# Two half-width products in place of two zero-padded full-width ones, in the scan of a memory layer

### Which function is being tuned?

```python
def _mlp(params, z):
    W0, W1, P0, P1 = params
    h = z @ W0 + z @ P0
    h = jax.nn.silu(h)
    return h @ W1 + h @ P1

def step(carry, xs):
    cp, cm = carry
    k_t, v_t, q_t, a_t, th_t, e_t = xs
    g = jax.vmap(jax.grad(loss_fn))(cp, k_t, v_t)
    s = lambda c: c[:, :, None]
    nm = jax.tree_util.tree_map(lambda m, gg: m * s(e_t) - s(th_t) * gg, cm, g)
    np_ = jax.tree_util.tree_map(lambda p, m: p * (1.0 - s(a_t)) + m, cp, nm)
    out_t = jax.vmap(_mlp, in_axes=(0, 0))(np_, q_t)
    ...
_, ys = jax.lax.scan(step, (cur_p, cur_m), xs)
```

### Which lines change?

The two products of a group write 64 output partitions each: the first partitions 0 to 63, the second 64 to 127. The stationary operand of each is the 64 columns of `cols` that hold the ones, and neither product adds to the other's result. The moving operand and the values of `hh` stay the same.

```diff
                             for b2 in range(2):
-                                mm = MM(hh(g), cols[:, b2, :], prod[:, g, 0, b2 * GW:(b2 + 1) * GW], start=b2 == 0, stop=b2 == 1)
+                                h = slice(b2 * DM, (b2 + 1) * DM)
+                                mm = MM(hh(g)[h, :], cols[:, b2, h], prod[:, g, 0, b2 * GW:(b2 + 1) * GW], start=True, stop=True)
                             mm.then_inc(hh_done, 1)
```

### What does the profiler show before the change?

How to read it: one execution, slowest core, us unless ns; L and a number is a source line. 1 busy time by engine, 2 the same in 40 slices (tenths; PEclk the granted TensorE clock), 3 DMA queues, 4 the chain that set the end, 5 groups by cost and what they waited for, 6 DMA issues and landing times. The chain is left out here.

```text
span 4448.7 us, 109537 instructions
## 1 busy us (share of the span) xinstructions
PE 3744.6 (84%) x44268; PEld 3132.7 (70%) x44268; DVE 2504.3 (56%) x8138; ACT 549.9 (12%) x1173; POOL 740.6 (17%) x1900
## 2 busy tenths in 40 slices
PE   6999999999999999697656566687998878859587
PEld 5898988769989887454424455687997778857444
DVE  4454545145455452223756888888787887852413
ACT  0101011310010112211211110101001000001011
POOL 1000000000000000000002434334343332332021
PEclk9999999999999999777855555555555555556589
DMA  1010000000000000100003110111000000021111
GB/s 37 16 17 2 16 2 16 2 6 16 2 16 16 2 1 2 25 0 4 0 10 91 32 35 29 31 29 31 26 25 32 22 29 24 22 75 46 21 39 27
DMA packets 189736, 96.97 MB, mean 22 GB/s; under 512 B 139463, under 2 KB 172535, under 8 KB 188632
## 3 DMA queue, kind: packets, MB, share of 16 engines
q1 hardware_dynamic: 183574, 84.19, 8.1%
q10 hardware_dynamic: 4626, 7.39, 0.4%
q0 software_dynamic: 1280, 2.10, 0.2%
HBM read 76.11 MB, written 15.96 MB: 21 GB/s over the span
## 5 line engine op out<-in xcount | busy, mean ns | idle before, releaser
L349 PEld LDWEIGHTS im_acc<-im_cwt,im_chan 128*128 128x128 f32 x2048 | 268.7, 191 | 123.0 <-issue 117.3
L468 ACT ACTIVATE im_a<-im_acc 128x512 f32<-128x512 f32 x256 | 152.9, 597 | 1376.7 <-PE im_acc L349 1376.7
L204 POOL DMA_DIRECT2D image_rows<-im_ho x16 | 9.6, 603 | 1761.2 <-DVEq L459 1761.2
L445 DVE COPY im_chan<-im_ring 128x512 f32<-128x512 f32 x192 | 132.8, 692 | 286.8 <-PE im_ring L296 286.8
L346 PE MATMUL im_acc<-im_u,im_e 97*128 97x512 f32 x512 | 265.3, 599 | 7.6 <-DVE im_u L439 7.6
L349 PE MATMUL im_acc<-im_cwt,im_chan 128*128 x2048 | 270.1, 274 | 0.0
L258 PE MATMUL im_ring<-im_d,im_a 128*128 128x128 f32 (+1 forms) x2048 | 242.5, 281 | 19.1 <-issue 12.9
L258 PEld LDWEIGHTS im_ring<-im_d,im_a 128*128 128x128 f32 x2048 | 239.5, 198 | 22.1 <-issue 18.5
L1641 PE MATMUL sc_ps<-H,sc_cols 128*128 128x128 f32 x768 | 231.2, 457 | 11.9 <-POOL H L1528 11.5
L439 DVE COPY im_u<-im_ring 80x512 f32<-80x512 f32 x256 | 171.6, 685 | 118.8 <-PE im_ring L290 118.8
L406 DVE COPY im_half_t<-im_ring 128x480 f32<-128x480 f32 x192 | 168.5, 903 | 116.5 <-PE im_ring L258 116.5
(11 more groups left out here) (394 smaller groups left out, 7460.3 us busy)
## 6 DMA issues: line engine op xcount, KB each, us to landing
sc_g_row<-mem_g_rows_dram SPq DMA_DIRECT2D x96, 256.0 KB, 3.5
im_wbd<-in_c_mix_dram SPq DMA_DIRECT2D x32, 400.0 KB, 6.1
sc_w_row<-mem_w_rows_dram SPq DMA_DIRECT2D x192, 64.0 KB, 2.5
sw_g_all<-sw_gates SPq DMA_DIRECT2D x8, 768.0 KB
mem_hist_h_dram<-sc_hist_h ACTq DMA_DIRECT2D x6, 512.0 KB, 3.0
mem_hist_dz_dram<-sc_hist_dz ACTq DMA_DIRECT2D x6, 512.0 KB, 3.7
mo_hist_dz<-mem_hist_dz_dram SPq DMA_DIRECT2D x8, 384.0 KB, 6.4
mo_hist_h<-mem_hist_h_dram SPq DMA_DIRECT2D x8, 384.0 KB, 6.5
```

What stands on the lines that cost most here:

```text
L349: mm = MM(acc[:, p % 2, m:512:4], chan[:, p % 2, m * 128:(m + 1) * 128], cwt[:, bass.ds(l, 1), :].rearrange("p a c -> p (a c)"), start=Fal ...
L468: nc.scalar.activation(a[:, g, :, :].rearrange("p c (w x) -> p (c w) x", x=32)[:, :, p * 4:p * 4 + 4], acc[:, p % 2, :].rearrange("p (c m) ...
```

### What were the times without the change?

| | |
|---|---|
| median of 3 runs | 4446.72 us (4445.55 to 4456.87) |
| span of the profiled execution | 4448.7 us |
| TensorE products, loads | 3744.6 us (84%), 3132.7 us (70%) |
| VectorE, GpSimd, ScalarE | 2504.3 us (56%), 740.6 us (17%), 549.9 us (12%) |
| the changed line 1641, products | 231.2 us, 768 records, from 2404.0 to 3958 us of the span |

### What was predicted before the run?

The scan was taken to hang mostly on VectorE, which waits behind TensorE's in-order queue; some 23 us at most could return. About 0.2 us in some 40 steps, 8 us off 4447 us, gave 4439 us, range 4420 to 4456.

### Did it help?

Change in run time: -0.37%.

The median went from 4447.74 us to 4434.38 us (five runs each), 13.4 us or 0.30% less. The ratio of the two, estimated over the runs, is 0.9963, with a 95% interval of 0.9949 to 0.9978: 10 to 23 us less.

What follows compares the result with a forecast made beforehand.

Steps and rivals of the forecast that it cites:

- nobody waits for the changed products themselves: In the scan, VectorE waited for the changed products directly only once, 1.0 us; they matter only as time on TensorE's queue.
- only the second group's matter: In a last-chunk step, the waits behind changed products come behind the second group's: 0.20 and 0.50 us.
- only two of four waits in a step could shrink: In a last-chunk step, 0.20 and 0.50 us could shrink; round trips of 0.67 and 0.76 us stay untouched.
- The ceiling of 23 us: VectorE's waits for lines 1648 and 1658: about a third of 70.5 us is the most a shorter product can return.
- 0.2 us in each of some 40 steps: Scan steps in which TensorE lags: about 0.2 us saved in each of some 40, 8 us less.
- The fully parallel case: Both array halves wholly side by side: 0.6 us of a group's 1.20 us goes, most of 23 us returns, 4424 us.
- no overlap: The array halves run one after the other: the moving columns keep the time, nothing changes, 4447 us; same 0.45.
- the middle value: Between side by side and one after the other on TensorE: 8 us less, 4439 us.
- The rival, that a change of width empties the engine: TensorE runs empty around each group: some 0.3 us more queue in 48 steps, 14 us, 4461 us; slower 0.17.

### Why was the prediction right?

**Forecast: 4439 us, about 8 us less, by a shorter stay in TensorE's queue. Measured: 13.4 us less by the medians, and 11.8 us less by the traces in the scan's stretch of the changed products.** The main cause: the two half-width products of the second group of batches run side by side, so that TensorE reaches the next products that VectorE waits for (the backward scores of line 1658) 0.32 us sooner in a step: 1.84 us instead of 2.16 us from the start of the products in front of the changed ones. In chunks 2 to 5 VectorE waits behind that queue in about half of the steps, and 33 of these 64 steps became shorter by 0.31 us on the mean.

- That nobody waits for the changed products themselves, and that only the second group's matter, held. With half-width products in the second group alone the stretch was 1543.3 us, in the first group alone 1553.9 us, against 1554.0 before and 1542.2 after. It is a property of the order: with the full-width products moved behind the next scores, VectorE waited 44.2 us for them directly, and the stretch was 20.9 us longer.
- That only two of four waits in a step could shrink held. Counted by group from VectorE's idle time in the two traces (gaps over 0.12 us), the wait for the second group's past products (line 1648, sums over the earlier chunks) fell from 13.0 to 7.8 us and that for the first group's backward scores from 6.1 to 0.8 us: 10.5 us of the 11.8. The other two, round trips from VectorE to TensorE and back, stayed at 25.5 and 25.6 us, and at 27.9 and 27.8 us. The ceiling of 23 us, guessed as a third of the waits, was 19.1 us by this count.
- The size was off in both of its terms. The forecast took 0.2 us in each of some 40 steps, 8 us. Measured were 0.31 us in 33 steps, 10.3 us; the other steps of chunks 2 to 5 gave 0.8 us together. Before the change only 32 steps had a wait behind the second group's products. So the saving was larger than forecast and the steps fewer, and the two errors partly cancel.
- The fully parallel case was priced at half of the 1.20 us that the four records took, 0.6 us, and the forecast took a value between that and no overlap. The halves of the array do run fully side by side: with one of the two half-width products left out, the time in the queue, from the start of the products in front to the start of those right behind, was 1.01 us instead of 1.02 us, and the stretch 1542.2 us in both. But a product less is worth only 0.43 us in the queue (1.31 to 0.88 us with one full-width product). The 1.20 us include a tail: the work behind starts 0.99 us after the first record. So the middle value came near the mark not because the products overlap in part, but because the full price was too high and a change of width takes some of it back. That part of the number was luck.
- The rival, that a change of width empties the engine, was real and overpriced, at 0.3 us. By the starts of the single records, the first half-width record starts 0.10 us behind the last record in front of it, where a full-width one starts 0.03 us behind, and the work behind starts 0.35 instead of 0.21 us after the last of them: 0.22 us in all. The second record follows the first after 0.27 instead of 0.35 us, which gives 0.08 us back; why it does is not shown. On balance the cost is 0.13 us. Where both products went to the same half of the array, it stood alone against the same serial work: 1.45 us in the queue instead of 1.31, and the stretch 2.6 us longer than before.

The Trainium skill, "TensorEngine Tiling (Array Packing)", section "Tiling Modes", says that different tiles can work in parallel and that a change of the tiling mode drains TensorE. The runs here agree with the first, as the second product is free; for the second they show a cost at the change and back, 0.13 us on balance, which fits a drain but doesn't show one.

TensorE's busy time in the scan fell by some 75 us (1230.5 to 1155.7 us in windows that hold the scan), and the scan by 11.7 us. The rest fell where TensorE waits for VectorE: ahead of line 1648 alone it idled 116.8 us before and 151.7 us after.

### What carries over to other kernels?

A product padded with zeros to full width, so that two results land on different halves of the partitions, can be written as two half-width products into the same PSUM columns. Here they ran side by side; reckon with the cost of changing width and back for each such pair, 0.13 us here at a granted clock of 0.52. Price it by the time from the product in front to the product that another engine waits for (0.32 us less here), not by the records' own time (0.50 us less), and count only the steps in which that engine does wait (about a third of the 96 here). Moving work within such a queue is no substitute for shortening it: with the gradient sums moved behind the next products, one wait fell by 7.6 us and the next rose by 11.3 us.

### What did the runs show that was not expected?

- Stages that no kernel here changes differ between executions by more than the change is worth. In the nine profiled executions the changed products began between 2397.1 and 2408.3 us, and from their last start to the end it took between 481.1 us and 499.4 us (481.6 to 499.4 us on one and the same chip). The profiled span fell by 18.8 us with the change; 6.9 us of that lie ahead of the changed products. The scan's stretch is steadier: 1554.0 and 1553.9 us, or 1542.2 and 1542.2 us, in pairs of executions that should agree.
- Records of one product pair overlap although they are issued in order: four half-width records on two halves take 0.70 us, two of them on one half 0.69 us, four on one half 1.12 us.
- Half as many columns to load don't pay for the change of width: with both products on one half of the array the mean load fell from 322 to 218 ns, but the pair held the queue 0.14 us longer than at full width.
